# The first instruction of the norm chain, called behind the gated products and the subtraction

**Profiler page.** One profiled execution on the slowest core, in us unless ns is written; L12 is line 12 of the kernel. 1 busy time (PEld: TensorE's weight loads), 2 busy tenths in 40 slices (PEclk: granted clock), 3 DMA queues, 4 the chain that ended last, 5 costly groups with the idle time before them and its releaser, 6 DMA issues.

```text
span 493.9 us, 19888 instructions; the slowest of 8 cores (486.9 to 493.9 us)
## 1 busy us (share of the span) xinstructions
PE 442.1 (90%) x8230; PEld 361.3 (73%) x8230; DVE 411.9 (83%) x859; ACT 338.6 (69%) x607; POOL 321.8 (65%) x204
## 2 busy tenths in 40 slices
PE   5376899989999999999989999999999999999974
PEld 4255677768877777877768777877877788887763
DVE  3677899976999999999996999999999989894424
ACT  2344487765777778787775777687786777867644
POOL 3877596683786696696685596696687669453100
PEclk9997999986999999999997999999999999999996
DMA  6806134233242244124223133234223112211200
GB/s 153 195 2 127 27 89 113 66 75 87 57 110 78 72 104 109 46 79 119 61 73 89 51 93 99 69 85 110 66 57 100 49 48 71 78 36 37 65 1 21
DMA packets 32328, 37.84 MB, mean 77 GB/s; under 512 B 5232, under 2 KB 23024, under 8 KB 32240
## 3 DMA queue, kind: packets, MB, share of 16 engines
q1 hardware_dynamic: 32240, 36.58, 29.2%
HBM read 18.21 MB, written 0.26 MB: 37 GB/s over the span
## 4 chain that ended last, share of the span: by engine, by line
PE 62%; DVE 12%; ACT 11%; issue 10%; POOL 2%; DMA 1%; SPq 1%; ACTq 0%; DVEq 0%; POOLq 0%
PE ring L1082 26%; PE pj L1082 14%; PE sc L1082 9%; PE ring L1115 7%; PE ring L1154 5%; ACT L649 3%; DVE e L873 3%; DVE gate L938 2%; ACT gate L649 2%; ACT pT L580 1%; DMA qsc_sb<-qsc_dram 1%; DVE xs L949 1%; PE ring L1225 1%; ACT kT L580 1%; DVE norm_v L827 1%
## 5 line engine op out<-in xcount | busy, mean ns | idle before, releaser
L505 POOL TENSOR_TENSOR t<-t,norm_r 128x1024 f32<-128x1024 f32 x48 | 90.4, 1904 | 113.7 <-DVE norm_r L798 113.7
L496 POOL TENSOR_TENSOR t<-t 128x1024 f32<-128x1024 f32 x48 | 112.6, 2367 | 3.4 <-DVE t L325 3.4
L815 DVE TENSOR_TENSOR t<-pj,rot 128x512 f32<-128x512 f32 x96 | 66.1, 689 | 20.6 <-ACT sq L575 17.2
L575 ACT ACTIVATE sq<-pj 128x512 f32<-128x512 f32 x96 | 57.4, 597 | 33.3 <-PE pj L1082 32.9
L1082 PEld LDWEIGHTS ring<-pT,v 64*64 64x64 f32 x2304 | 54.1, 138 | 20.2 <-issue 18.1
L1082 PE MATMUL ring<-pT,v 64*64 64x32 f32 x2304 | 62.7, 225 | 5.1 <-issue 4.9
L1082 PE MATMUL pj<-w_hi,xs_hi 128*128 128x512 f32 x96 | 46.6, 485 | 21.3 <-DVE xs_lo L955 17.0
L325 DVE TENSOR_TENSOR t<-pj,rot 128x512 f32<-128x512 f32 x96 | 65.4, 681 | 0.0
L827 DVE TENSOR_REDUCE norm_v<-sq 128x32 f32<-128x2048 f32 x24 | 54.6, 2277 | 0.0
L515 POOL TENSOR_TENSOR pn<-e,den 128x1024 f32<-128x1024 f32 x24 | 45.7, 1904 | 12.1 <-DVE den L891 12.1
L1082 PE MATMUL ring<-pT,v_sb 64*64 64x32 f32 x768 | 53.0, 223 | 0.1
(11 more groups left out here) (119 smaller groups left out, 1010.7 us busy)
## 6 DMA issues: line engine op xcount, KB each, us to landing
v<-v_sb SPq DMA_DIRECT2D x96, 128.0 KB, 2.4
wst<-wqkv_dram SPq DMA_DIRECT2D x66, 128.0 KB, 2.6
v<-v_sb SPq DMA_DIRECT2D x84, 64.0 KB, 2.0
wo_sb<-wo_dram SPq DMA_DIRECT2D x24, 128.0 KB, 2.8
wf_sb<-wf_dram SPq DMA_DIRECT2D x18, 134.5 KB, 2.9
wf_sb<-wf_dram SPq DMA_DIRECT2D x6, 134.0 KB, 3.0
qsc_sb<-qsc_dram SPq DMA_DIRECT2D x6, 128.0 KB, 4.1
v<-wqkv_dram SPq DMA_DIRECT2D x6, 128.0 KB, 4.6
```

The costliest lines, as they stand in the source:

```text
L496: nc.gpsimd.tensor_tensor(v, v, t2[:, g, :], ALU.add).then_inc(joined.sem, 1)
L505: nc.gpsimd.tensor_tensor(v, v, norm_r[:, n % NORMS, g * H:g * H + H].unsqueeze(2).to_broadcast([P, H, D]), ALU.mult).then_inc(normed.sem, 1)
L575: nc.scalar.activation(sq[:, c // 2, h:h + 512], pj[c % 2][:], ACT.Square).then_inc(squared.sem, 1)
L815: nc.vector.tensor_tensor(t1[:, n % 2, g, h:h + 512].rearrange("p (h d) -> p h d", h=heads), bank[:].rearrange("p (h d) -> p h d", h=heads ...
```

**Old kernel.**

| what | value |
|---|---|
| median time of 3 runs (lowest, highest) | 491.35 us (491.33, 491.85) |
| span of the profiled execution, slowest core | 493.9 us (cores: 486.9 to 493.9) |
| mean granted TensorE clock, cores 3 and 6 | 0.966 (493.9 us) and 0.989 (487.0 us) |
| busy: PE, DVE, ACT, POOL | 442.1, 411.9, 338.6, 321.8 us |
| chain that ended last, by engine | PE 62%, DVE 12%, ACT 11%, issue 10% |
| PE idle before the first projection matmuls (L1082, pj) | 21.3 us, 17.0 of it until DVE xs_lo L955 |
| DVE L837 (the instruction that is moved), 24 of them | 33.3 us busy, 1387 ns mean, 170 ns at least |
| DVE L785 (the second of the chain), 24 of them | 4.0 us busy, 166 ns mean |
| POOL L474 (low part of the weights), in the layers' steps | 1828 ns median |

**Reference program.**

```python
x = L0_attn_x                                   # (8, 512, 128)
xn = _layernorm(x)
s = causal_attention(xn)                        # one head of 128, scores over 512 tokens
y = xn
for i in range(6):                              # DEPTH
    # attention in windows of 32 tokens with the window before; 16 heads of 64
    q, k, v = split(shift_tokens(y) @ Wqkv[i])
    q, k = l2norm(q) * q_scale[i], l2norm(k) * k_scale[i]     # t / max(|t|, 1e-12)
    q, k = rotary(q), rotary(k)
    y = softmax(8.0 * q @ k.T, masked) @ v @ Wo[i] + y
    # feed-forward: 341 hidden values
    a, gate = split(layernorm(shift_tokens(y)) * g + b @ W1[i] + b1[i])
    y = (a * gelu(gate)) @ W2[i] + b2[i] + y
x = x + s * silu(y)
```

**Change tried.**

`norms(s + 1, 0)` raises the sums of squares in `norm_v` to at least 1e-24, in place. It is called after `subtract(s)`, directly ahead of the second instruction of its chain, and no longer between `maxima(s)` and `gated_values`. Nothing else differs.

```diff
@@ -1037,11 +1037,11 @@
                 affine(s - 2)
                 sums_of_squares(s + 1)
                 maxima(s)
-                norms(s + 1, 0)
                 gated_values(s - 2, 0)
                 gated_values(s - 2, 1)
                 gated_values(s - 2, 2)
                 subtract(s)
+                norms(s + 1, 0)
                 norms(s + 1, 1)
                 causal_reciprocal(s + 1)
                 norms(s + 1, 2)
```

**After the run.** The edit saved 1.2% of the run time.

The changed kernel took 487.32 us in the median of its first 5 runs (485.17 to 495.2), beside 491.85 us for the kernel before; the ratio is 0.9878, with a 95% interval of 0.984 to 0.9916, a gain of some 6 us. In some executions of any of these kernels a part of the cores runs slower; the profile of the first measurement fell on such a one (cores 4 and 5 took 493.4 and 489.7 us, the others 473.8 to 480.2 us), the ratios leave such executions out, and steps are read from core 2.

A forecast was written before the change was run, and what follows sets the result against it. VectorE's chain of waits up to xs_lo was taken to bound the changed part; fifteen steps at 0.65 to 0.73 us gave 9.8 to 11 us, cut to 9.5 us: 482.0 us, range 478.5 to 486.5.

The forecast's parts named there:

- the coincidence of two ends: Old place of the floor: it ends at 240.08, GpSimd's weight subtraction at 240.04; read as held back by GpSimd.
- The 1.56 us: Floor going from 1.73 to 0.17 us; not all gained, since TensorE must then deliver the output product.
- 0.65 to 0.73 us per step: Gain per long step on the path; a step without the wait takes 17.10 us, 0.73 less than 17.83.
- Fifteen steps: Steps with the long form at undisturbed clock and on the path: 9.8 to 11 us in all.
- less a little: Taken off for steps that TensorE bounds anyway, leaving a gain of 9.5 us.
- About 19 of 24 are long: Floors held beside GpSimd's weight subtraction, judged by the floors' total of 33.3 us.
- The feared other side: TensorE at the lower clock more often, 3.7 us per step; three or more bring 493 us; slower 0.03.

The follow-up runs named there:

- second measurement: The changed kernel run again with no edit, beside another 6 runs of the kernel before (493.0 us): 483.00 us, ratio 0.9801 (0.9772 to 0.983).

**Why the prediction was right.**

The forecast was 482.0 us, in 478.5 to 486.5, 9.35 us less than the 491.35 us before. The first measurement gave 487.3 us; by the ratio that is 6.0 us less, or 485.4 us from 491.35, inside the range and two thirds of the forecast gain. The time as such lies 0.8 us above the range, and 486.7 us, the median without the execution with slow cores, 0.2 us above it. The second gave 483.0 us, some 10 us below the kernel before beside it, as much as forecast. The direction and the mechanism held in both, the size fully only in the second.

**Main cause: a 1.7 us wait of VectorE for GpSimd, put ahead of the gated products, is gone.** The moved instruction, a floor on 128x32 sums of squares, stood directly behind the maximum, where GpSimd subtracts a chunk of the next layer's weights (1.82 us). There it took 1.73 us and ended within 0.05 us of GpSimd's instruction; behind the softmax subtraction GpSimd is idle and it takes 0.17 us. The records of the 24 floors fell from 33.3 to 5.3 us, and VectorE's busy time by 23.6 us with the same instructions. I argued this from the coincidence of two ends in the trace; over the eight cores of the kernel before, all 162 floors on record for more than 0.25 us end within 0.05 us of a GpSimd instruction that began before them. Three runs bear it out. With a second `tensor_scalar` of that size put back in the old place, the kernel took 494.7 us, and that instruction 1.74 us. With GpSimd's subtraction cut to half its columns and the floor left where it was, the floor fell to 0.93 us and the kernel took 484.5 us. With a reciprocal of the same tile and the same semaphore wait in the old place, it took 0.34 us and the kernel 483.9 us. So neither the order, nor the place as such, nor the semaphore wait is the cause.

The Trainium skill, page "SBUF — State Buffer", section "Who interferes with whom", has a rule for it: VectorE and GpSimd share a pair of SBUF ports under an exclusive lock; `tensor_scalar` can take it in a two-port mode, an instruction with two SBUF inputs needs its read side, and one with at most one SBUF input outside those modes does not contend. The runs agree: `tensor_scalar` 1.73 us, `scalar_tensor_tensor` with both inputs in SBUF 1.76 us, reciprocal, with one, 0.34 us. That the lock is the mechanism is the page's word; the runs show which instruction waits, and for how long.

**The 1.56 us were not all gained, as forecast.** I had expected 0.65 to 0.73 us per step, the upper figure from a step of the last layer, which has no weight subtraction and took 17.10 us. A step of the usual length went from 17.83 to 17.03 us, 0.8 us. The rest became a wait for TensorE: VectorE idles 0.56 us ahead of the layer output, which adds TensorE's product. In the median of 17 steps of one core each, this output starts 5.23 us after the step's maximum in the kernel before, and 4.43 us after it in the second measurement of the changed kernel; it stays at 4.43 us with a reciprocal of 0.34 us or a reduction of 0.55 us more put on VectorE in every step, and with that reduction the kernel takes 483.6 us. So 4.43 us is where TensorE's product comes, and TensorE sets the step.

**The sum.** Fifteen steps at 0.65 to 0.73 us were counted, less a little: 9.5 us. "About 19 of 24 are long" was near: in the trace of the slowest core 17 floors took 1.6 us or more, three 0.74 to 1.40 us and four 0.17 or 0.18 us. Compare two cores with TensorE at the full clock from 60 us on to the last steps, of 487.0 us before and 472.7 us in the second measurement. The 18 steps from the third maximum on average 17.95 us and 17.35 us, 0.60 us each or 10.8 us in all: more steps gained than I counted, and each less on average than I put, because on both cores some steps are drawn out (the longest 18.55 us and 18.16 us). Of the 14.3 us between the two cores, 3.4 us lie ahead of these steps, 1.9 of them before the first maximum, where the cores of one kernel differ by up to 3.6 us anyway; they are not shown to be a gain of the change. Over the runs of the second measurement the gain is 9.8 us for the median core and 10 us for the slowest. So the size of the sum was right in part by two errors that offset each other.

**The feared other side did not come.** It was that TensorE, with less idle time, would be granted the lower clock (1.2 instead of 2.4 GHz) more often, at 3.7 us for each step drawn out so. The mean granted clock was 0.979 and 0.982 in the two measurements, and 0.981 in the kernel before. Steps of 19 us or more stand 14 times in the trace of the kernel before, all eight cores together, and twice in that of the second measurement; this is one execution of each. Why the gain was smaller in the first measurement (6 instead of 10 us) stays open.

**A theory that fell.** I held at first that only the `tensor_scalar` form was caught. The same floor written as a `scalar_tensor_tensor` in the old place took 1.76 us again and the kernel 492.5 us, no gain at all.

**What to carry to other kernels.**

An instruction whose record is ten times as long as its twins' may be held and not slow. Here the profile booked the hold as busy time, with no idle time and no releaser: compare the shortest and the longest record of a group, and see whether its end coincides with the end of something on another engine. Where VectorE and GpSimd work at the same time, try to put small `tensor_scalar` and two-input SBUF instructions where GpSimd is idle. What stood beside GpSimd unharmed here were the reciprocal (0.34 us), a reduction with a PSUM source (0.55 us for 128x384 in each of 24 steps), and gated products with a PSUM source (0.85 us for three, with and without GpSimd's subtraction beside them). Before counting the whole hold as gain, look for a step that lacks it: here the next engine took back half.

**What the runs showed of the hardware that I had not expected.**

- A `scalar_tensor_tensor` on 128x32 in SBUF is held like a `tensor_scalar`: 1.76 us beside GpSimd's subtraction, 0.18 us without it. A reciprocal on the same tile is not: 0.34 us in either case.
- The hold cost VectorE only. GpSimd's subtraction took 1.80 to 1.84 us with VectorE waiting for it, and 1.80 to 1.85 us with the floor moved away. In every held step GpSimd had begun first; no run has the other order.
- Shortening the hold from 1.74 to 0.93 us brought the same step (17.03 us) as removing it.
